# A three-part tower: softplus with a biased logarithm and its correction on GpSimd, and activation roundings moved from VectorE to ScalarE

### What does this kernel compute?

```python
# 1: two blocks of this (384 channels, 16 states)
xr = silu(conv4(xr) + conv_b)
dt, Bm, Cm = split(xr @ x_proj_w)
delta = softplus(dt @ dt_proj_w + dt_proj_b)
h = scan(exp(delta * A), delta * Bm * xr)
x = x + (h @ Cm + xr * D) * silu(res) @ out_proj_w
# 2: attention with weights relu(1 + qk + qk^2/2) / sum, 12 heads
h = h + attn(layernorm(h))
# 3: feed-forward block of two such layers, width 512, y = silu(gate) * up between
def activation_quant(x):
    scale = 127.0 / max(max(abs(x)), EPS_Q)
    return clip(round(x * scale), -128, 127) / scale
def weight_quant(w):
    scale = 1.0 / max(mean(abs(w)), EPS_Q)
    return clip(round(w * scale), -1, 1) / scale
h = bitlinear(x, w, g)   # activation_quant(rmsnorm(x, g)) @ weight_quant(w)
```

### What was edited?

- The softplus is formed otherwise. The logarithm reads e with a bias of 1, and goes to SBUF. GpSimd forms (e + 1) - 1 in a new pass (`grow`) and subtracts it from the logarithm (`rest`); VectorE forms max(s, 0) + e in the bank of s (`base`) in place of the error, and adds the two as before. ScalarE's passes for the positive part and for 1 + e are gone.
- The product of B and C lies on partitions 64 to 79 (before: 0 to 15), and the three matmuls that spread B, C and their product are issued together (`spread_bcg`).
- Rounding the activations ahead of each of the two quantised products (`round_input`, `round_hidden`) is done on ScalarE, in place of VectorE. So are the sums of the weights' magnitudes; the ternary weights' clamping takes one VectorE pass for each weight instead of two, and ScalarE subtracts the constant as it stores them. B's and B·C's first products wait for that store, which reads the memory that they write.
- The order of the steps on every engine and the tables of banks are new (most of the lines of the diff). ScalarE loads tables 20 times instead of 22. ScalarE's list now has the weights' sums behind the second `square_sums`, and the store before the second chunk's softplus.

```diff
@@ -344,26 +347,16 @@
                     act.wait_ge(du_ready, 3 * (j - NG) + c + 1)
                 nc.scalar.activation(dl[:, j % NG, c, :], bank[:, S_BANKS[j][c], :], ACT.Abs).then_inc(abs_done, 1)
 
-            def positive_part(j, c):
-                act.wait_ge(s_ready, 3 * j + 3)
-                if j:
-                    act.wait_ge(delta_ready, 3 * (j - 1) + c + 1)
-                nc.scalar.activation(relu_s[:, c, :], bank[:, S_BANKS[j][c], :], ACT.Relu).then_inc(relu_done, 1)
-
             def exponential(j, c):
                 act.wait_ge(abs_done, 3 * j + c + 1)
                 nc.scalar.activation(dl[:, j % NG, c, :], dl[:, j % NG, c, :], ACT.Exp,
                                      scale=-1.0).then_inc(exp_done, 1)
 
-            def one_plus(j, c):
+            def logarithm(j, c):
                 act.wait_ge(exp_done, 3 * j + c + 1)
-                act.wait_ge(relu_done, 3 * j + c + 1)
-                nc.scalar.activation(bank[:, S_BANKS[j][c], :], dl[:, j % NG, c, :], ACT.Identity,
-                                     bias=1.0).then_inc(u1_done, 1)
-
-            def logarithm(j, c):
-                act.wait_ge(err_done, 3 * j + c + 1)
-                nc.scalar.activation(bank[:, S_BANKS[j][c], :], bank[:, S_BANKS[j][c], :], ACT.Ln).then_inc(ln_done, 1)
+                if j:
+                    act.wait_ge(delta_ready, 3 * (j - 1) + c + 1)
+                nc.scalar.activation(log_s[:, c, :], dl[:, j % NG, c, :], ACT.Ln, bias=1.0).then_inc(ln_done, 1)
 
             def silu_input(j, c):
                 act.wait_ge(conv[c], 3 * j + 3)
@@ -527,6 +520,32 @@
                                      .rearrange("p (k n) -> p k n", k=KH), ACT.Identity,
                                      bias=neg_rne[0:KP, :]).then_inc(qxt_ready, 1)
 
+            def round_input(s):
+                act.wait_ge(step1_ready, s + 1)
+                nc.scalar.activation(xg[:, s % SG, :], xg[:, s % SG, :], ACT.Identity, scale=step1[:, s:s + 1],
+                                     bias=pos_rne[:, :]).then_inc(x_rounded, 1)
+
+            def round_hidden(s):
+                act.wait_ge(step2_ready, s + 1)
+                nc.scalar.activation(yg[:, s % SG, :], yg[:, s % SG, :], ACT.Identity, scale=step2[:, s:s + 1],
+                                     bias=pos_rne[:, :]).then_inc(y_rounded, 1)
+
+            def weight_magnitudes():
+                act.wait_ge(wstep, 1)
+                act.wait_ge(ld_f, 32)
+                nc.scalar.activation(arena[0:KP, 0:KH * 2 * F], win_f, ACT.Abs, accum_out=wsum[0:KP, 0:1])\
+                    .then_inc(wsum_ready, 1)
+                act.wait_ge(wsum_ready, 1)
+                nc.scalar.activation(arena[:, 0:FC * D], wout_f, ACT.Abs, accum_out=wsum[:, 1:2]).then_inc(wsum_ready, 1)
+                act.wait_ge(wsum_ready, 2)
+
+            def store_weights():
+                act.wait_ge(wstep, 8)
+                nc.scalar.activation(wq1[:, :, :].rearrange("p k n -> p (k n)"), win_f, ACT.Identity,
+                                     bias=neg_rne[0:KP, :]).then_inc(wq_ready, 1)
+                nc.scalar.activation(wq2[:, :, :].rearrange("p c n -> p (c n)"), wout_f, ACT.Identity,
+                                     bias=neg_rne[:, :]).then_inc(wq_ready, 1)
+
             def silu_gate(s):
                 if s == 0:
                     act.wait_ge(o_ready, 12)
...
@@ -558,428 +577,412 @@
             take_xt(0, 0)
             take_xt(0, 1)
             square_sums(1)
+            weight_magnitudes()
             scale(1)
             first_tap(0, 0)
             first_tap(0, 1)
+            first_tap(0, 2)
             take_xt(1, 0)
             take_xt(1, 1)
             square_sums(2)
             silus()
             silu_gate_in(0, 0)
-            first_tap(0, 2)
+            silu_gate_in(0, 1)
...
+            logarithm(0, 1)
+            logarithm(0, 2)
+            first_tap(2, 2)
+            take_xp(1)
+            square_sums(3)
+            store_weights()
             magnitude(1, 0)
...
@@ -1036,17 +1039,14 @@
                     nc.tensor.matmul(bank[:, S_BANKS[j][c], :], wdt[at:at + STEP_ROWS, j // NG, c * P:(c + 1) * P],
                                      dbl[at:at + STEP_ROWS, j % 2, :], start=True, stop=True).then_inc(s_ready, 1)
 
-            def spread_b(j):
+            def spread_bcg(j):
                 pe.wait_ge(dbl_ready, j + 1)
+                pe.wait_ge(bc_ready, j + 1)
                 nc.tensor.matmul(bank[:, B_BANKS[j], :], picked0[B_AT:B_AT + NS, :], dbl[B_AT:B_AT + NS, j % 2, :],
                                  start=True, stop=True).then_inc(b_ready, 1)
-
-            def spread_cg(j):
-                pe.wait_ge(dbl_ready, j + 1)
-                pe.wait_ge(bc_ready, j + 1)
                 nc.tensor.matmul(bank[:, C_BANKS[j], :], picked0[C_AT:C_AT + NS, :], dbl[C_AT:C_AT + NS, j % 2, :],
                                  start=True, stop=True).then_inc(c_ready, 1)
-                nc.tensor.matmul(bank[:, G_BANKS[j], :], not_first[:, :], bc[:, j % 2, :],
+                nc.tensor.matmul(bank[:, G_BANKS[j], :], not_first[G_AT:G_AT + NS, :], bc[G_AT:G_AT + NS, j % 2, :],
                                  start=True, stop=True).then_inc(g_ready, 1)
 
             def states_pe(j):
...
 
+            def grow(j, c):
+                pool.wait_ge(exp_done, 3 * j + c + 1)
+                nc.gpsimd.tensor_scalar(grown[:, c, :], dl[:, j % NG, c, :], 1.0, 1.0, ALU.add,
+                                        ALU.subtract).then_inc(grown_done, 1)
+
             def rest(j, c):
-                pool.wait_ge(err_done, 3 * j + c + 1)
-                pool.wait_ge(relu_done, 3 * j + c + 1)
-                nc.gpsimd.tensor_tensor(relu_s[:, c, :], relu_s[:, c, :], dl[:, j % NG, c, :],
+                pool.wait_ge(grown_done, 3 * j + c + 1)
+                pool.wait_ge(ln_done, 3 * j + c + 1)
+                nc.gpsimd.tensor_tensor(log_s[:, c, :], log_s[:, c, :], grown[:, c, :],
                                         ALU.subtract).then_inc(rest_done, 1)
 
             def step_times_input(j, c):
...
-            def weight_magnitudes():
-                dve.wait_ge(wstep, 1)
-                dve.wait_ge(ld_f, 16 * 2)
-                nc.vector.tensor_reduce(wsum[0:KP, 0:1], win_f, AX_X, ALU.add, apply_absolute_value=True).then_inc(wsum_ready, 1)
-                nc.vector.tensor_reduce(wsum[:, 1:2], wout_f, AX_X, ALU.add, apply_absolute_value=True).then_inc(wsum_ready, 1)
 
             def ternary_weights():
                 dve.wait_ge(wtot_ready, 1)
@@ -2146,12 +2131,9 @@
                     nc.vector.tensor_scalar(w, w, winv[0:n, j:j + 1], RNE, ALU.mult, ALU.add).then_inc(wstep, 1)
                 dve.wait_ge(wstep, 6)
                 for w in (win_f, wout_f):
-                    nc.vector.tensor_scalar(w, w, RNE, 1.0, ALU.subtract, ALU.min).then_inc(wstep, 1)
-                dve.wait_ge(wstep, 8)
-                nc.vector.tensor_scalar(wq1[:, :, :].rearrange("p k n -> p (k n)"), win_f, -1.0, None, ALU.max).then_inc(wstep, 1)
-                nc.vector.tensor_scalar(wq2[:, :, :].rearrange("p c n -> p (c n)"), wout_f, -1.0, None, ALU.max).then_inc(wstep, 1)
+                    nc.vector.tensor_scalar(w, w, RNE + 1.0, RNE - 1.0, ALU.min, ALU.max).then_inc(wstep, 1)
                 nc.vector.tensor_scalar(wmean[:, :], wmean[:, :], 1.0 / QMAX, None, ALU.mult).then_inc(wstep, 1)
-                dve.wait_ge(wstep, 11)
+                dve.wait_ge(wstep, 9)
 
 
             def raise_squares(j):
@@ -2163,14 +2145,14 @@
                 dve.wait_ge(dbl_ready, j + 1)
                 if j >= 2:
                     dve.wait_ge(g_ready, j - 1)
-                nc.vector.tensor_tensor(bc[:, j % 2, :], dbl[B_AT:B_AT + NS, j % 2, :],
+                nc.vector.tensor_tensor(bc[G_AT:G_AT + NS, j % 2, :], dbl[B_AT:B_AT + NS, j % 2, :],
                                         bank[C_AT:C_AT + NS, XP_BANKS[j], :], ALU.mult).then_inc(bc_ready, 1)
 
-            def error(j, c):
-                g = j % NG
-                dve.wait_ge(u1_done, 3 * j + c + 1)
-                nc.vector.scalar_tensor_tensor(dl[:, g, c, :], bank[:, S_BANKS[j][c], :], 1.0, dl[:, g, c, :],
-                                               ALU.subtract, ALU.subtract).then_inc(err_done, 1)
+            def base(j, c):
+                dve.wait_ge(exp_done, 3 * j + c + 1)
+                s_bank = bank[:, S_BANKS[j][c], :]
+                nc.vector.scalar_tensor_tensor(s_bank, s_bank, 0.0, dl[:, j % NG, c, :], ALU.max, ALU.add)\
+                    .then_inc(base_done, 1)
 
             def convolve(j, c, tap):
                 dve.wait_ge(tap0, 3 * j + c + 1)
@@ -2183,10 +2165,10 @@
 
             def delta(j, c):
                 dve.wait_ge(rest_done, 3 * j + c + 1)
-                dve.wait_ge(ln_done, 3 * j + c + 1)
+                dve.wait_ge(base_done, 3 * j + c + 1)
                 if j >= 2:
                     dve.wait_ge(short_ready, j - 1)
```

(215 more changed lines are left out.)

2072 lines of the change are left out of this document (951 added, 1121 removed).

### What did one profiled run look like?

One profiled execution on the slowest core, in us unless ns is written; L12 is line 12 of the kernel. 1 busy time (PEld: TensorE's weight loads), 2 busy tenths in 40 slices (PEclk: granted clock), 3 DMA queues, 4 the chain that ended last, 5 costly groups with the idle time before them and its releaser, 6 DMA issues.

```text
span 368.3 us, 6291 instructions
## 1 busy us (share of the span) xinstructions
PE 298.6 (81%) x1714; PEld 167.9 (46%) x1714; DVE 301.1 (82%) x772; ACT 286.5 (78%) x596; POOL 201.6 (55%) x190
## 2 busy tenths in 40 slices
PE   0099966995688897886879689899999999998784
PEld 0144422323246362325553337574856774666443
DVE  3037899979979999999899997973557598899997
ACT  2349999867799889899995989865657996897663
POOL 6753035983586955747978739546103334247460
PEclk9999995799999999998999999999999999999869
DMA  6993000000000000000000000000000000000012
GB/s 156 112 285 86 1 2 0 0 3 0 0 2 1 1 2 0 2 0 2 1 0 4 0 0 4 3 0 2 1 3 2 2 1 2 13 13 21 12 36 84
DMA packets 7135, 7.88 MB, mean 21 GB/s; under 512 B 1643, under 2 KB 6138, under 8 KB 7098
## 3 DMA queue, kind: packets, MB, share of 16 engines
q1 hardware_dynamic: 5464, 5.71, 5.2%
q0 software_dynamic: 768, 1.57, 3.3%
q10 hardware_dynamic: 866, 0.17, 0.2%
HBM read 5.87 MB, written 1.57 MB: 20 GB/s over the span
## 4 chain that ended last, share of the span: by engine, by line
PE 33%; DVE 20%; issue 17%; POOL 15%; ACT 13%; DMA 1%; DVEq 0%; ACTq 0%; POOLq 0%
PE bank L1014 5%; POOL du L1871 4%; POOL pair L1877 3%; DVE arena L2210 3%; PE bank L1146 3%; PE bank L1115 3%; PE bank L1195 3%; PE bank L1159 3%; POOL arena L1865 3%; PE bank L1020 2%; PE bank L1181 2%; POOL arena L1883 2%; DVE arena L2223 2%; PE bank L1118 2%; DVE pair L2180 2%
## 5 line engine op out<-in xcount | busy, mean ns | idle before, releaser
L1014 PE MATMUL bank<-ring,win 128*128 128x512 f32 x96 | 51.9, 676 | 17.4 <-ACT ring L384 5.6
L2180 DVE SCALAR_TENSOR_TENSOR pair<-bank,cw,pair 128x504 f32<-128x504 f32 (+2 forms) x72 | 51.1, 737 | 9.5 <-ACT pair L337 7.2
L1883 POOL TENSOR_TENSOR arena<-arena 128x512 f32<-128x512 f32 x24 | 37.0, 1546 | 31.7 <-DVE arena L2223 19.2
L1865 POOL TENSOR_TENSOR arena<-arena,dl 128x512 f32<-128x512 f32 x24 | 32.6, 1364 | 36.1 <-DVE dl L2172 34.3
L1096 PE MATMUL bank<-wout,pair 128*128 128x192 f32 x192 | 37.7, 353 | 7.5 <-DVE arena L2204 2.6
L1096 PEld LDWEIGHTS bank<-wout,pair 128*128 128x128 f32 x192 | 34.0, 205 | 13.2 <-issue 4.7
L1014 PEld LDWEIGHTS bank<-ring,win 128*128 128x128 f32 x96 | 18.5, 211 | 43.6 <-issue 20.0
L1871 POOL TENSOR_TENSOR du<-dl,pair 128x512 f32<-128x512 f32 x24 | 32.1, 1349 | 2.7 <-DVE dmin L2189 2.7
L2210 DVE TENSOR_TENSOR_SCAN arena<-arena 128x512 f32<-128x512 f32 x24 | 31.2, 1309 | 0.0
L1877 POOL TENSOR_TENSOR pair<-pair,arena 128x512 f32<-128x512 f32 x24 | 30.2, 1276 | 0.0
L1902 POOL TENSOR_TENSOR pair<-pair,gout 128x512 f32<-128x512 f32 x16 | 20.8, 1300 | 11.4 <-DVE pair L2390 5.8
(11 more groups left out here) (175 smaller groups left out, 832.4 us busy)
## 6 DMA issues: line engine op xcount, KB each, us to landing
out<-h SPq DMA_DIRECT2D x16, 96.0 KB, 1.6
win<-in_w SPq DMA_DIRECT2D x2, 384.0 KB, 3.8
arena<-ffn_in_t SPq DMA_DIRECT2D x1, 768.0 KB, 8.1
wout<-out_w SPq DMA_DIRECT2D x2, 288.0 KB, 3.5
win_rest<-in_w SPq DMA_DIRECT2D x2, 192.0 KB, 3.5
arena<-ffn_out_t SPq DMA_DIRECT2D x1, 384.0 KB, 9.1
wa<-w_qkv SPq DMA_DIRECT2D x1, 384.0 KB
h<-emb,idx POOLq DMA_INDIRECT x16, 5.6
```

What stands on the lines that cost most here:

```text
L1014: nc.tensor.matmul(bank[:, IN_BANKS[j][m], :], win[:, j // NG, m * P:(m + 1) * P], xtr[:, j % 2, i, :], start=True, stop=False)
L1865: nc.gpsimd.tensor_tensor(relu_s[:, c, :], relu_s[:, c, :], dl[:, j % NG, c, :], ALU.subtract).then_inc(rest_done, 1)
L1883: nc.gpsimd.tensor_tensor(yv[:, c, :], yv[:, c, :], bx[:, c, :], ALU.add).then_inc(yv_done, 1)
L2180: nc.vector.scalar_tensor_tensor(acc, seqs(bank[:, IN_BANKS[j][c], :])[:, :, 0:LEN - tap], cw[:, j // NG, c, TAPS - 1 - tap:TAPS - tap], a ...
```

### What were the times without the change?

| | |
|---|---|
| median of three runs | 371.95 us |
| span of the profiled execution | 368.3 us |
| TensorE (matmul) busy | 298.6 us, 81% |
| VectorE busy | 301.1 us, 82% |
| ScalarE busy | 286.5 us, 78% |
| GpSimd busy | 201.6 us, 55% |
| chain that ended last | TensorE 33%, VectorE 20%, issue 17%, GpSimd 15%, ScalarE 13% |
| table loads on ScalarE | 22 of 1283 ns |
| VectorE's error passes (L2172) | 24 of 681 ns, 16.2 us |
| VectorE's sums of the weights' magnitudes | 2.28 and 0.94 us |
| ScalarE's wait for the root before the second scaling (at 24.9 us) | 1.37 us |

### Did it help?

Change in run time: +0.87%.

The kernel takes 375.25 us (median of 20 runs, 372.34 to 378.0), against 371.98 us before (median of 20 runs on the same chip). The ratio is 1.0087, 95% interval 1.006 to 1.0114: slower by 0.9%, where 364 us was forecast. The profiled executions span 373.5 and 368.3 us: these two differ by 5.2 us, the medians by 3.3.

What follows compares the result with a forecast made beforehand. The prediction took VectorE to set the pace in the state-space chunks, and a chain of waits across engines from 300 us on. 372 - 5 - 4 + 1.5 gave about 364.5; it predicted 364 us, range 355 to 375.

Steps and rivals of the forecast that it cites:

- VectorE's work per chunk stays: State-space chunks: VectorE's error pass (16.2 us) becomes a base pass of like size, leaving its work per chunk unchanged.
- The size of the new pass: State-space chunks: GpSimd's 24 added passes cost at most 33 us, bringing it from 121 to about 150 of 175 us.
- the softplus chain keeps its length: State-space chunks: one-plus and error (0.62 + 0.68 us) are replaced by a GpSimd pass of about 1.3 us.
- 5 us back from VectorE's idle time: State-space chunks, 50 to 225 us: shorter queues elsewhere give back 5 of VectorE's 12 idle us.
- The last section: From 300 us on: moving 32 roundings from VectorE to ScalarE at about equal length evens the load, gaining 4 us.
- The start: Weights' sums (about 3 us) enter ScalarE's queue ahead of the first taps, 1.4 us hidden: about 1.5 us lost.
- The way in which it was said that the change could lose: Chunks: deltas wait for GpSimd, about 1 us lost in each of eight; ScalarE's roundings delay the last section: 378 us.

### Why was the prediction wrong?

The main cause of the measured 0.9% is GpSimd's new pass, (e + 1) - 1 for each of the 24 blocks, which the prediction took to cost VectorE nothing. With the pass alone left out, the changed kernel takes 366.0 us, 0.9866 of the kernel before (0.9795 to 0.9938); with it 375.3 us, 1.0087. It acts on the state-space chunks through VectorE, which sets their pace: up to the last scan VectorE was busy 207.7 us without the pass and 214.2 with it, and idle 30.8 against 35.3.

Point by point:

- **"VectorE's work per chunk stays" was the step that failed.** Its instructions stayed, their lengths did not. Scans of 1309 ns took 1709 ns (24 of them: +9.1 us) and skips (the pass that adds the input times D) of 809 ns took 916 (+2.2 us), and up to the last scan VectorE was busy 9.7 us longer, though the sums of the weights' magnitudes and a pass of clamping for each weight had gone. The stretched passes are those whose sources lie in SBUF alone; VectorE's passes with a source in PSUM kept their length (deltas 685 and 683 ns). Even a pass of one source, on 128x192 in SBUF, went from 392 to 550 ns. It is GpSimd working at the same time that stretches them: with GpSimd's gating passes cut to one column and VectorE's list unchanged, VectorE's busy time fell by 8.5 us, its idle time did not fall, and the kernel took 368.4 us (0.9885).
- **What the new pass adds to this.** With the pass the last scan ends 11.0 us later. Of these, 6.5 us are longer instructions on VectorE: 3.8 in two kinds of tiny ones (128x4, 277 to 611 ns, and 128x3, 462 to 599 ns, 8 of each) and 2.2 in the scans, of which one of 4.16 us makes 1.9. The other 4.5 us are idle time, 3.4 of them deltas that wait for GpSimd (0.1 to 3.5 us). The tiny ones that take over 0.4 us each end within 0.03 us of a two-source pass of GpSimd, none with the new pass itself. This reads as if the new pass does most of its harm by where it pushes GpSimd's other passes; no run shows that by itself.
- In the Trainium skill, "SBUF — State Buffer", section "Who interferes with whom", VectorE and GpSimd share a pair of ports, a VectorE instruction with two SBUF inputs contends with a GpSimd instruction that reads SBUF, and the loser is fully blocked for the whole instruction. For GpSimd's two-source passes the traces agree: where three scans met gating passes, they took turns, each ending 1.06 to 1.08 us after the one before, and a scan that started together with two subtractions lasted 4.16 us. For the one-source pass they do not: beside it alone, with 1.92 to 2.00 us for a pass, two scans took 1.22 and 1.56 us, so it held a scan up by 0.35 us at most. There the measured lengths decide.
- **The new order has its part in it.** Without the new pass the scans in the new order still took 1618 ns; in the old order, with the new softplus, they took 1268 ns with the pass and 1332 without it. The new lists place the scans beside GpSimd's passes: added up over the timelines, 23.3 us of two-source GpSimd passes lie beside scans in the changed kernel and 24.7 without the new pass, against 14.9 before and 10.8 and 15.6 in the two kernels in the old order. With the new pass exchanged for one of two sources it is 36.4 us, and the scans take 1844 ns. What the order buys for it is large: the new softplus on the old lists took 405.4 us (1.0917), with 27.1 us of deltas waiting for GpSimd, of which 3.5 are left.
- **The size of the new pass was wrong.** It was taken from the two-source subtraction, 1364 ns, as at most 33 us in all; it measured 2037 ns and 48.7 us. With it "the softplus chain keeps its length" was wrong as well: passes of 0.62 and 0.68 us gave way to one of about 2.0, not of 1.3. The Trainium skill has, in "GPSIMD Engine Reference", section "Engine selection", elementwise work of one input at about line rate and that of two inputs as about twice slower; this one-input pass, with two operations, took 1912 ns at its shortest and the two-input ones about 1260. But the size is not what cost the time: exchanged for a two-source pass of 1532 ns it gave 376.7 us (1.0162, an interval that overlaps that of the change), with scans of 1844 ns and skips of 1162.
- **"5 us back from VectorE's idle time" was right in its mechanism and small beside the rest.** Up to the last scan its idle time fell by 3.6 us. With the new pass left out it fell by 8.1 us, and the last scan ended at 238.5 us, against 243.4 before. So the forecast gain is there without the new pass, and gone with it. From the first delta to the last add into h the chunks took 7.6 us longer, where 5 us less were forecast: this term alone is 12.6 us off.
- **The last section came to the number that was forecast, and part of that is luck.** 4 us were forecast, and the part behind the last add went from 96.0 to 92.0 us. With the roundings put back on VectorE it took 96.9 us in the trace (the kernel 377.4 us; its ratio of 1.0164 has an interval that overlaps that of the change). But TensorE's granted clock in that part was 0.95 before, 1.00 in the changed kernel and 0.94 with the roundings put back. In two other kernels where it was 0.96, the part took 94.5 us with the roundings on ScalarE and 96.1 with them on VectorE: 1.6 us. How much of the 4 us the roundings gave, beyond that, is open. The rounding was predicted at equal length on ScalarE; it took 858 ns instead of 648, and 554 instead of 424, so ScalarE is busy 83.6 of those 92.0 us.
- **The start.** 1.5 us were forecast as lost at the start, ahead of the first taps of the convolution, by the weights' sums in ScalarE's list. The first taps began at the same time (27.65 and 27.62 us), and the first delta 1.6 us later (53.1 to 54.7). With the new pass left out and the sums still in ScalarE's list, it started 26.0 us behind the first tap, against 25.4 before and 27.1 in the changed kernel. So 1.0 us of the loss goes with the new pass; whether the sums or the new order cost the other 0.6 was not tried. That 1.5 us were forecast here and 1.6 measured is luck.
- **The way in which it was said that the change could lose,** 378 us, had GpSimd as the queue that the deltas wait for. That wait was only 3.5 us in the changed kernel, and the deltas' waiting for all engines went from 3.4 to 3.7 us. GpSimd does harm chiefly while nothing waits for it.

What stays open: how the stretching without the pass divides between the places of the scans and chance. No kernel with the new softplus and the scans moved away from GpSimd's passes was tried.

### What carries over to other kernels?

Work given to an engine with idle time is not free if that engine shares a way to memory with the one that sets the pace. Compare the mean ns of instructions that the change did not touch, before and after: 1309 against 1709 ns shows at a glance what a table of busy shares hides, since stretched instructions count as busy. Cut the bounding engine's time into busy and idle up to a common event; if the busy part grew with the same instructions, look for contention first. And judge a changed dependency chain together with the order of the lists: the same softplus took 405 us in the old lists and 375 us in the new ones, which also have the roundings on ScalarE.

### What did the runs show of the hardware?

- VectorE's scan on 128x512 in SBUF took 1.21 us with GpSimd idle and 1.22 to 1.56 beside GpSimd's one-source pass alone. Beside two-source passes, the scans that had started ahead of the pass kept 1.19 to 1.21 us, most others took 1.6 to 2.24 us and one 4.16. The two-source passes, 1.26 us alone, took up to 2.22 beside scans. Where three scans met gating passes they took turns, each ending 1.06 to 1.08 us after the one before.
- Even tiny VectorE instructions waited. The one that raises 128x4 sums took 156 to 1232 ns, and the one on 128x3 that finds how far the deltas fall short took 132 to 1314 ns, close to the length of one GpSimd pass:

```profile
60.29 1.18 DVE L2142 TENSOR_SCALAR ms<-ms 128x4 f32<-128x4 f32 x1
61.39 1.31 DVE L2178 CUSTOM_DVE_ANT_0 short<-enough,dmin 128x3 f32<-128x3 f32 x1
```
```profile
58.96 3.72 POOL L1837 TENSOR_TENSOR du<-dl,pair 128x512 f32<-128x512 f32 x3
62.65 1.04 POOL L1821 TENSOR_TENSOR rstd<-ms,neg_half 128x4 f32<-128x4 f32 x1
```

  The first ends at 61.5 us and the second at 62.7. GpSimd's three passes, a third of 3.72 us each, end at about 60.2, 61.4 and 62.7 us: each tiny instruction ends with one of them.
- GpSimd's pass of one source and two operations with constants took 1912 ns at its shortest; a product or difference of two sources of the same shape took about 1260 ns.
- ScalarE's rounding with a scale for each row and a bias took 858 ns on 128x512 in SBUF, and VectorE's 648 ns.
